# Operand stacks through DRAM: five blocks written per batch, two overlapping reads back

## The chip, the cores and the metric

The kernel runs on one core of one Trainium2 chip. The metric is device time in microseconds (us) of one execution. The kernel before was timed three times: 266.66, 264.47 and 266.51 us, median 266.51 us.

## The reference, cut to what matters

The input x holds 16 batches of a 128 x 256 matrix (channels x tokens). For each batch the first half computes self-attention with 8 heads of 16 channels, in which queries, keys and values are the same projection, and a 0/1 mask works on keys and on queries:

```
q      = transpose(x) @ Wq.T                      # 256 x 128, cut into 8 heads of 16
scores = scale * q_head @ q_head.T                # 256 x 256 for each head
logits = (scores*cmask + (1-cmask)*(-1e30)) * rmask
ctx    = softmax(logits) @ q_head
hidden = transpose(ctx @ Wo.T)                    # 128 x 256
```

The second half takes the 2048 rows of `hidden` (256 numbers each) through a layer of 8 experts: a router picks the best expert for each row, its softmax weight over the best two scales the result, and the expert computes `(silu(h @ gate) * (h @ up)) @ down` with 176 inner channels. The output is x plus that.

## The kernel before, in words

**Scores out of bfloat16 parts.** The scores are wanted at nearly float32 precision from bfloat16 matmuls. So the masked projection of a batch (128 partitions, one per channel, x 256 tokens) is split by GpSimd into three bfloat16 parts p0, p1, p2 (`make_parts`, L267 to L284), whose sum is the float32 value. Six products of parts are added up in one matmul by stacking them along the contraction: 6 slots x 16 channels of a head = 96 rows. The left operand holds the parts in the order `LEFT`, the right one in the order `RIGHT` (L26, L27). This pair is a "stack": a tile of 128 partitions x 2 sides x 8 heads x 256 tokens (L105), of which there are `NSTACK` = 5 that batches use in turn. Behind the 96 rows lie one row for the mask (`read_mask`) and two rows for the row maxima (`write_max`, issued by ScalarE).

**How a stack is filled.** `stack_part` (L381) is one DMA from SBUF to SBUF: it copies one part, 128 rows of 512 bytes, into every sixth partition of one side. A batch needs twelve such DMAs. SyncE (SP) issues eight of them (`stack_parts`, L417) and ScalarE (ACT) four, one every second head. TensorE's `scores_for_max(b, 0)` (L513) waits until all twelve of the batch have landed.

**The steps.** All engines run a software pipeline of `STEPS` = 20 steps. In step s, TensorE works head by head on the first scores of batch s (`scores_for_max`, L520), the second scores of batch s-2 (`scores_for_exp`, L532), and for batch s-3 on the product with the values, the transposes and the output projection; at head 2 it projects batch s+3 (`project_q`), whose parts GpSimd then makes in step s. The order within each engine is written out by hand; semaphores join the engines.

**SP's list in step s** (L458 to L470), in order: load x and the mask of batch s+5, the eight stack copies and the mask row of batch s+2, the router row of batch s-5 (`write_row`, which waits for `gate_made`), one copy of a batch of x from DRAM into the last 256 columns of `rows_dram` (`write_x`, L428), and one of 14 loads of expert weights (`load_experts`). SP's instructions leave in this order; a wait on one holds all that are behind it.

**Behind the steps.** When all 16 batches have their router scores, ranks and a table of rows by expert are made, then 23 tiles of 128 rows are gathered from `rows_dram` by GpSimd (L363), go through their expert, and are scattered to the output (L359).

Of the kernel before, what the change touches and what calls it, by code (L numbers as in the profile page):

```python
# [8 lines left out]
BF16 = mybir.dt.bfloat16  # L9
# [6 lines left out]
P = 128  # L16
NEG = -1e30
NH = 8
DK = P // NH
# [2 lines left out]

LEFT = (0, 1, 2, 0, 0, 1)  # L26
RIGHT = (0, 1, 0, 1, 2, 0)  # L27
ROWS = 6 * DK
ROW_MASK = ROWS
ROW_MAX = ROW_MASK + 1  # L30
# [2 lines left out]
NSTACK = 5  # L33
NPARTS = 4
# [6 lines left out]
def adaln_ffn(nc, x, cond, wqT, woT, routerT, guT, dnT, out):  # L41
    B, D, T = x.shape
# [13 lines left out]
    XROW = HL + 1  # L56
    ROW = XROW + T
# [5 lines left out]
    with ctx:  # L63
# [3 lines left out]
        def sem(name):  # L67
            return ctx.enter_context(nc.semaphore(name))

        def sems(name, n):  # L70
            return [sem(f"{name}{i}") for i in range(n)]

        bank = [ctx.enter_context(nc.psum_tensor(f"bank{i}", [P, 512], F32)) for i in range(8)]
        Q, VM, POST, PV = 5, 6, 7, 4

        rows_dram = nc.dram_tensor("rows_dram", [TOK, ROW], F32, kind="Internal").ap()

        ident = sb("ident", [P, P])
# [25 lines left out]
        parts = sb("parts", [P, NPARTS, 3, T], BF16)  # L104
        stack = [sb(f"stack{r}", [P, 2, NH, T], BF16) for r in range(NSTACK)]  # L105
# [65 lines left out]
        x_out = sem("x_out")  # L171
# [9 lines left out]
        first_parts = sem("first_parts")  # L181
        stack_in = sems("stack_in", NSTACK)
        mask_in = sems("mask_in", NSTACK)
        v_done = sem("v_done")
        v_copied = sem("v_copied")
        s1_done = sem("s1_done")
# [6 lines left out]
        s2_done = sem("s2_done")  # L193
# [44 lines left out]
        def there(b):  # L238
            return 0 <= b < B

        def q_home(b):

            return bank[{0: PV, 2: POST}.get(b, Q)]
# [8 lines left out]
        def _(pool):  # L252
# [14 lines left out]
            def make_parts(b):  # L267
                k, r = b % 2, b % NPARTS
                pool.wait_ge(q_copied, q_count(b))
                pool.wait_ge(cond_all_in[b % NCOND], 16 * (b // NCOND + 1))  # L270
                if b == 2:
                    pool.wait_ge(first_parts, 2)
                g.tensor_tensor(qm[:, k, :], q_sb[:, b % NQ, :], cond_all[:, b % NCOND, :], ALU.mult).then_inc(qm_made, 1)  # L273
                pool.wait_ge(qm_made, b)
                if b >= NPARTS:
                    old = b - NPARTS
                    pool.wait_ge(stack_in[old % NSTACK], 16 * 12 * (old // NSTACK + 1))
                g.tensor_copy(parts[:, r, 0, :], qm[:, k, :]).then_inc(part0_made, 1)
                pool.wait_ge(part0_made, b)
                g.tensor_tensor(rest[:, k, :], qm[:, k, :], parts[:, r, 0, :], ALU.subtract).then_inc(rest_made, 1)  # L280
                g.tensor_tensor(parts[:, r, 1, :], qm[:, k, :], parts[:, r, 0, :], ALU.subtract).then_inc(parts_made, 1)
                pool.wait_ge(rest_made, b)
                pool.wait_ge(parts_made, 2 * b - 1)
                g.tensor_tensor(parts[:, r, 2, :], rest[:, k, :], parts[:, r, 1, :], ALU.subtract).then_inc(parts_made, 1)  # L284
# [61 lines left out]

            for k in range(3):
                pool.wait_ge(h_out[k], 16 * len(range(k, B, 3)))
            pool.wait_ge(x_out, 16 * B)
            pool.wait_ge(take_made, 1)  # L350
            out_rows = out.rearrange("b d t -> (b d) t")

# [28 lines left out]
        def stack_part(eng, b, side, slot):  # L381

            part = (LEFT, RIGHT)[side][slot]
            eng.dma_start(stack[b % NSTACK][slot:ROWS:6, side, :, :],  # L384
                          parts[:, b % NPARTS, part, :]).then_inc(stack_in[b % NSTACK], 16)

        def need_parts(eng, b):
            if b == 0:
                eng.wait_ge(first_parts, 2)
            else:  # L390
                eng.wait_ge(parts_made, 2 * b)
            if b >= NSTACK:
                eng.wait_ge(s2_done, NH * (b - NSTACK + 1))

        def stack_first(eng, side):

# [10 lines left out]
        @block.sync  # L407
        def _(sp):
            def read_mask(b):
                k = b % NSTACK  # L410
                if b == 0:
                    sp.wait_ge(mask_made, 2)
                if b < NSTACK:
                    sp.wait_ge(rows_made, b + 1)
                sp.dma_start(stack[k][ROW_MASK:ROW_MASK + 1, :, :, :], mask2[b:b + 1, :, :, :]).then_inc(mask_in[k], 16)  # L415

            def stack_parts(b):  # L417
                need_parts(sp, b)
                for slot in range(6):
                    stack_part(sp, b, 0, slot)  # L420
                for slot in range(2):
                    stack_part(sp, b, 1, slot)

            def write_row(b):
                sp.wait_ge(gate_made, b + 1)
                sp.dma_start(rows_dram[b * P:(b + 1) * P, 0:XROW], h_sb[:, b % 3, :]).then_inc(h_out[b % 3], 16)

            def write_x(b):  # L428
                sp.dma_start(rows_dram[b * P:(b + 1) * P, XROW:ROW], x[b]).then_inc(x_out, 16)  # L429

            def load_experts(i):
                if i < 8:
                    k, e = i // 4, i % 4 * 2
                    sp.dma_start(gu_sb[:, k, e:e + 2, :],  # L434
                                 guT[e:e + 2, k * P:(k + 1) * P, :].rearrange("e p i -> p e i")).then_inc(experts_in, 16)
                elif i < 12:
                    e = (i - 8) * 2
                    sp.dma_start(dn_sb[:, e:e + 2, :], dnT[e:e + 2, 0:P, :].rearrange("e i t -> i e t")).then_inc(experts_in, 16)
                else:
                    e = (i - 12) * 4  # L440
                    sp.dma_start(dn2_sb[:, e:e + 4, :], dnT[e:e + 4, P:I, :].rearrange("e i t -> i e t")).then_inc(experts_in, 16)

            for b in range(4):
                load_x(sp, b)
            stack_first(sp, 0)
            load_x(sp, 4)
            load_cond(sp, 4)
            need_parts(sp, 1)
            for slot in range(6):
                stack_part(sp, 1, 0, slot)  # L450
            stack_parts(2)
            for b in range(3):
                read_mask(b)
            sp.dma_start(wo_sb[:, :], woT).then_inc(wo_in, 16)
            sp.dma_start(turn_rt[:, 0, P:CX], routerT[0:P, :]).then_inc(router_in, 16)
            sp.dma_start(turn_rt[:, 1, 0:E], routerT[P:2 * P, :]).then_inc(router_in, 16)

            for s in range(STEPS):  # L458
                if there(s + 5):
                    load_x(sp, s + 5)  # L460
                    load_cond(sp, s + 5)
                if s >= 1 and there(s + 2):
                    stack_parts(s + 2)
                    read_mask(s + 2)
                if there(s - 5):
                    write_row(s - 5)
                if there(s - 2):
                    write_x(s - 2)
                if 0 <= s - 2 < N_EXPERT_DMAS:
                    load_experts(s - 2)  # L470
            write_row(B - 1)

        @block.tensor
        def _(pe):
# [38 lines left out]
            def scores_for_max(b, h):  # L513
                k, n = b % NSTACK, NH * b + h
                if h == 0:
                    pe.wait_ge(stack_in[k], 16 * 12 * (b // NSTACK + 1))
                if n >= 2:
                    pe.wait_ge(max_done, n - 1)
                for q in range(NT):
                    mm = t_.matmul(bank[h % 2][:, q * T:(q + 1) * T], stack[k][0:ROWS, 0, h, q * P:(q + 1) * P],  # L520
                                   stack[k][0:ROWS, 1, h, :], start=True, stop=True)
                mm.then_inc(s1_done, 1)
# [161 lines left out]
        def _(act):  # L684
# [73 lines left out]
            for s in range(STEPS):  # L758
                for h in range(NH):
                    if there(s - 2):  # L760
                        exponential(s - 2, h)
                    if h % 2 == 0 and there(s + 2):
                        if h == 0:
                            need_parts(act, s + 2)
                        stack_part(act, s + 2, 1, 2 + h // 2)
                    if h == 0 and there(s - 4):
                        copy_hidden(s - 4)
                    if h == 1 and there(s - 3):
                        copy_products(s - 3)
                    if h == 2 and there(s + 3):  # L770
                        copy_q(s + 3)
                    if h == 3 and there(s - 1):
                        write_max(s - 1)
                    if h == 5 and there(s - 4):
                        exp_gap(s - 4)
                    if h == 5 and there(s):
                        copy_v(s)
                    if h == 6 and there(s - 3):
                        copy_context(s - 3)
# [224 lines left out]
```

## Time and profile before

| | |
|---|---|
| median of three runs | 266.51 us (264.47 to 266.66) |
| profiled execution, its own time | 266.11 us |
| its span in the profile | 264.4 us |
| TensorE matmuls busy | 222.9 us (84%) |
| TensorE weight loads busy | 145.2 us (55%) |
| VectorE busy | 142.8 us (54%) |
| ScalarE busy | 134.2 us (51%) |
| GpSimd busy | 114.6 us (43%) |
| DMA | 44923 packets, 34.38 MB |

The span is what one core's instructions cover; the execution's own time is 1.7 us longer. Matmuls are pipelined, so a busy TensorE isn't at its peak. Instructions that issue DMAs are not counted as busy; they stand in the timeline under the queue's name (SPq, ACTq). The chain of waits, followed back from the last instruction, tells which engine or queue set the time in each stretch.

### The profile page before, as it was taken

What the parts mean: (1) busy time and instruction counts of PE and PEld (TensorE: products, weight loads), DVE (VectorE), ACT (ScalarE), POOL (GpSimd) and SP (SyncE); (2) the same over time, 40 slices, a digit from 0 to 9 for tenths busy, and PEclk for the clock granted to TensorE, in tenths of its full rate; (3) what the DMA queues carried; (4) which work ended last, traced back from release to release, by engine and by line L of the source; (5) the groups of instructions that cost most, each with busy time, mean ns of one, the idle gap of its engine ahead of it and who ended that gap; (6) DMA issues with size and microseconds to landing.
All of it is one profiled execution on the core that took longest, in us unless ns stands there. A gap on an engine that the chain in (4) does not pass through costs nothing.

```text
span 264.4 us, 5356 instructions
## 1 busy us (share of the span) xinstructions
PE 222.9 (84%) x1697; PEld 145.2 (55%) x1697; DVE 142.8 (54%) x364; ACT 134.2 (51%) x321; POOL 114.6 (43%) x213
## 2 busy tenths in 40 slices
PE   7989789899889879789989998312999988999970
PEld 6978466566457556456756644211656644665630
DVE  3878667787777668578867722490132312223320
ACT  2422758687667658558767887401233313334310
POOL 4856444653353254154101100157447565565341
PEclk9999999999999999999999999855699997999995
DMA  5784746576568657666654620005625343343100
GB/s 169 168 193 98 188 127 185 126 201 183 142 187 215 170 152 189 163 167 171 174 145 120 185 64 21 28 14 129 195 60 143 91 122 110 106 125 102 53 21 0
DMA packets 44923, 34.38 MB, mean 130 GB/s; under 512 B 5900, under 2 KB 42911, under 8 KB 44896
## 3 DMA queue, kind: packets, MB, share of 16 engines
q1 hardware_dynamic: 31120, 20.61, 29.3%
q0 software_dynamic: 2944, 8.24, 10.8%
q10 hardware_dynamic: 10832, 5.20, 7.5%
q8 instruction: 14, 0.23, 0.4%
q14 instruction: 13, 0.11, 0.1%
HBM read 16.91 MB, written 7.28 MB: 92 GB/s over the span
## 4 chain that ended last, share of the span: by engine, by line
PE 40%; SPq 37%; issue 6%; DMA 5%; DVE 3%; POOL 3%; another core or an unknown queue 2%; ACT 1%; ACTq 0%; POOLq 0%; DVEq 0%
SPq L384 25%; PE bank L646 11%; PE bank L666 5%; PE bank L544 5%; PE bank L637 3%; PE bank L532 3%; PE bank L664 3%; PE bank L520 3%; DMA stack<-parts 2%; SPq L415 2%; SPq L379 2%; SPq L372 2%; SPq L429 2%; SPq L434 2%
## 5 line engine op out<-in xcount | busy, mean ns | idle before, releaser
L831 DVE TENSOR_REDUCE row_max<-bank 128x2 f32<-128x512 f32 x128 | 84.9, 687 | 32.5 <-PE bank L520 32.2
L710 ACT ACTIVATE probs<-bank 128x512 f32<-128x512 f32 x128 | 76.1, 599 | 34.2 <-PE bank L532 32.1
L520 PE MATMUL bank<-stack 96*128 96x256 bf16 x256 | 49.6, 275 | 13.3 <-DMA stack<-parts 13.2
L532 PE MATMUL bank<-stack 99*128 99x256 bf16 x256 | 48.9, 272 | 0.2
L520 PEld LDWEIGHTS bank<-stack 96*128 96x128 bf16 x256 | 20.1, 97 | 33.8 <-DMA stack<-parts 17.8
L359 POOL DMA_INDIRECT out<-y_sb,put_i x23 | 23.1, 1005 | 27.4 <-DVE y_sb L977 21.5
L646 PE MATMUL bank<-gu_sb,gotT 128*128 x92 | 34.7, 504 | 0.0
L544 PE MATMUL bank<-probs,v_sb 128*32 128x256 f32 x512 | 34.3, 385 | 0.2 <-ACT probs L710 0.2
L273 POOL TENSOR_TENSOR qm<-q_sb,cond_all 128x256 f32<-128x256 f32 x15 | 11.0, 735 | 52.7 <-ACT q_sb L695 49.5
L969 DVE SCALAR_TENSOR_TENSOR act_sb<-silu,got,bank 128x176 f32<-128x176 f32 x23 | 9.1, 397 | 43.9 <-ACT silu L795 32.6
L532 PEld LDWEIGHTS bank<-stack 99*128 99x128 bf16 x256 | 24.0, 97 | 6.6 <-ACT probs L710 2.2
L363 POOL DMA_INDIRECT got<-rows_dram,take_i x23 | 22.5, 977 | 9.2 <-issue 6.7
L789 ACT COPY gotT<-bank 128x256 f32<-128x256 f32 x23 | 8.5, 372 | 31.3 <-PE bank L637 26.1
L646 PEld LDWEIGHTS bank<-gu_sb,gotT 128*128 128x128 f32 x92 | 17.3, 209 | 6.1 <-issue 1.8
L544 PEld LDWEIGHTS bank<-probs,v_sb 128*32 128x32 f32 x512 | 13.4, 109 | 12.7 <-issue 3.8
L795 ACT ACTIVATE silu<-bank 128x176 f32<-128x176 f32 x23 | 7.3, 317 | 24.0 <-PE bank L646 19.5
L500 PE MATMUL bank<-ident 128*128 128x128 f32 x122 | 17.8, 288 | 1.6 <-POOL ident L257 1.6
L977 DVE TENSOR_TENSOR y_sb<-bank,got 128x256 f32<-128x256 f32 x23 | 9.8, 425 | 15.6 <-PE bank L666 7.8
L301 POOL TENSOR_TENSOR earlier<-earlier,onehot 128x8 bf16<-128x8 bf16 x16 | 3.2, 198 | 33.4 <-DVE onehot L867 33.4
L500 PEld LDWEIGHTS bank<-ident 128*128 128x128 f32 x122 | 16.1, 202 | 1.9 <-POOL ident L257 1.6
L666 PE MATMUL bank<-dn_sb,actT 48*128 x46 | 16.1, 430 | 0.0
L637 PE MATMUL bank<-ident,got 128*128 128x128 f32 x46 | 11.0, 324 | 6.0 <-DMA got<-rows_dram,take_i 6.0
(113 smaller groups left out, 298.7 us busy)
## 6 DMA issues: line engine op xcount, KB each, us to landing
stack<-parts SPq DMA_DIRECT2D x124, 64.0 KB, 2.4
stack<-parts ACTq DMA_DIRECT2D x68, 64.0 KB, 2.7
gu_sb<-in_guT SPq DMA_DIRECT2D x8, 352.0 KB, 4.0
rows_dram<-h_sb SPq DMA_DIRECT2D x16, 132.5 KB, 2.0
x_sb<-in_x SPq DMA_DIRECT2D x16, 128.0 KB, 3.8
rows_dram<-in_x SPq DMA_DIRECT2D x16, 128.0 KB, 2.7
cond_all<-in_cond SPq DMA_DIRECT2D x12, 128.0 KB, 4.2
dn_sb<-in_dnT SPq DMA_DIRECT2D x4, 256.0 KB, 3.5
```

The lines of the kernel that those rows point to most:

```text
L359: g.indirect_dma_start(out_rows, bass.IndirectOffsetOnAxis(ap=put_i[:, m:m + 1], axis=0), y_sb[c][:, :], None, bounds_check=TOK - 1, oob_i ...
L363: g.indirect_dma_start(got[c][:, :], None, rows_dram[:, :], bass.IndirectOffsetOnAxis(ap=take_i[:, n:n + 1], axis=0)).then_inc(got_in[c], 16)
L384: eng.dma_start(stack[b % NSTACK][slot:ROWS:6, side, :, :], parts[:, b % NPARTS, part, :]).then_inc(stack_in[b % NSTACK], 16)
L500: t_.matmul(bank[3][:, 0:P], ident[:, :], ident[:, :], start=True, stop=True)
L520: mm = t_.matmul(bank[h % 2][:, q * T:(q + 1) * T], stack[k][0:ROWS, 0, h, q * P:(q + 1) * P], stack[k][0:ROWS, 1, h, :], start=True, stop ...
L532: mm = t_.matmul(bank[2 + h % 2][:, q * T:(q + 1) * T], stack[k][0:ROWS2, 0, h, q * P:(q + 1) * P], stack[k][0:ROWS2, 1, h, :], start=True ...
L544: mm = t_.matmul(bank[PV][c * VC:(c + 1) * VC, g * T:(g + 1) * T], v_sb[:, b % NV, k, HG * g + c, :], probs[:, HG * g + c, k, :], start=(k ...
L637: mm = t_.transpose(bank[0][:, k * P:(k + 1) * P], got[c][:, at:at + P], ident[:, :])
L646: mm = t_.matmul(bank[1 + m2][:, 0:I2], gotT[:, m2, k, :], gu_sb[:, k, bass.ds(e, 1), :].rearrange("p a i -> p (a i)"), start=(k == 0), st ...
L666: t_.matmul(bank[4 + m2][:, 0:T], actT[0:IR, m2, 1, :], dn2_sb[:, bass.ds(e, 1), :].rearrange("p a t -> p (a t)"), start=False, stop=True) ...
L710: a.activation(probs[:, h, :, :].rearrange("p k t -> p (k t)"), bank[2 + h % 2][:, 0:NT * T], ACT.Exp, scale=float(DK) ** -0.5).then_inc(e ...
L831: v.tensor_reduce(row_max[:, b % 2, :, h:h + 1], bank[h % 2][:, 0:NT * T].rearrange("p (q k) -> p q k", q=NT), AX.X, ALU.max).then_inc(max ...
```

## The change

For the batches 0, 1 and 2 a stack is filled as before, by twelve copies (with other orders of the six products, and with all six right-hand copies of batch 2 issued by ACT). For the batches 3 to 15 the way is new:

- `write_parts` (SP): a batch's parts go to a DRAM tensor as five blocks of 128 x 256 bfloat16, in the order p2 p0 p1 p0 p2, with three DMAs (p0 and p2 are each written twice by one DMA with a broadcast source).
- `read_stack` (SP): each side of the stack is read back by one DMA. A row of it is 4 KB: eight partitions of a block, which are the 8 heads of one channel. The left side is two runs of three blocks (blocks 0 to 2 and 1 to 3), the right side three runs of two blocks (1 and 2, 2 and 3, 3 and 4); the runs overlap in DRAM.
- In SP's step s, `read_stack(s+2)` stands where the eight copies stood, and waits for the writes of that batch (and until the stack's former batch is used up, a wait that stood in `need_parts`); `write_parts(s+3)` stands at the end of the step. ACT issues no copies from step 1 on.
- GpSimd waits for the DRAM writes of the batch four back, no longer for its stack, before it overwrites the parts.
- x is copied into `rows_dram` four batches at a time, in the steps 3, 7, 11 and 15.

```diff
-LEFT = (0, 1, 2, 0, 0, 1)
-RIGHT = (0, 1, 0, 1, 2, 0)
+HOMES = ((1, 3), (2,), (0, 4))
+LEFT = (2, 0, 1, 0, 1, 0)
+RIGHT = (0, 1, 1, 0, 0, 2)
+RUNS = ((0, 2, 3), (1, 3, 2))
+NDIRECT = 3
...
+        parts_dram = nc.dram_tensor("parts_dram", [B, 5, P, T], BF16, kind="Internal").ap()
...
+        def stack_count(b):
+            return sum(16 * (12 if i < NDIRECT else 2) for i in range(b % NSTACK, b + 1, NSTACK))
+        def parts_count(b):
+            return sum(16 * 3 for i in range(b % NPARTS, b + 1, NPARTS) if i >= NDIRECT)
...
                 if b >= NPARTS:
-                    old = b - NPARTS
-                    pool.wait_ge(stack_in[old % NSTACK], 16 * 12 * (old // NSTACK + 1))
+                    parts_read(pool, b - NPARTS)
...
-            pool.wait_ge(x_out, 16 * B)
+            pool.wait_ge(x_out, 16 * len(range(0, B, 4)))
...
-            def stack_parts(b):
+            def stack_direct(b):
                 need_parts(sp, b)
                 for slot in range(6):
                     stack_part(sp, b, 0, slot)
-                for slot in range(2):
-                    stack_part(sp, b, 1, slot)
+
+            def write_parts(b):
+                sp.wait_ge(parts_made, 2 * b)
+                for part in range(3):
+                    home = HOMES[part]
+                    if len(home) == 1:
+                        sp.dma_start(parts_dram[b, home[0], :, :], parts[:, b % NPARTS, part, :]).then_inc(parts_out[b % NPARTS], 16)
+                    else:
+                        step = home[1] - home[0]
+                        sp.dma_start(parts_dram[b, home[0]:home[1] + 1:step, :, :].rearrange("n p t -> p n t"),
+                                     parts[:, b % NPARTS, part:part + 1, :].to_broadcast([P, 2, T])).then_inc(parts_out[b % NPARTS], 16)
+
+            def read_stack(b):
+                sp.wait_ge(parts_out[b % NPARTS], parts_count(b))
+                if b >= NSTACK:
+                    sp.wait_ge(s2_done, NH * (b - NSTACK + 1))
+                for side in range(2):
+                    first, runs, n = RUNS[side]
+                    block = P * T
+                    of = bass.AP(tensor=parts_dram.tensor, offset=(b * 5 + first) * block,
+                                 ap=[[block, runs], [NH * T, n * DK], [1, NH * T]])
+                    sp.dma_start(stack[b % NSTACK][0:ROWS, side, :, :].rearrange("p h t -> p (h t)"), of).then_inc(stack_in[b % NSTACK], 16)
...
             def write_x(b):
-                sp.dma_start(rows_dram[b * P:(b + 1) * P, XROW:ROW], x[b]).then_inc(x_out, 16)
+                sp.dma_start(rows_dram[b * P:(b + 4) * P, XROW:ROW], x[b:b + 4].rearrange("b d t -> (b d) t")).then_inc(x_out, 16)
...
                 if s >= 1 and there(s + 2):
-                    stack_parts(s + 2)
+                    read_stack(s + 2)
                     read_mask(s + 2)
                 if there(s - 5):
                     write_row(s - 5)
-                if there(s - 2):
-                    write_x(s - 2)
+                if s % 4 == 3 and there(s - 3):
+                    write_x(s - 3)
                 if 0 <= s - 2 < N_EXPERT_DMAS:
                     load_experts(s - 2)
+                if there(s + 3):
+                    write_parts(s + 3)
...
-                    if h % 2 == 0 and there(s + 2):
+                    if s == 0 and h < 6:
                         if h == 0:
-                            need_parts(act, s + 2)
-                        stack_part(act, s + 2, 1, 2 + h // 2)
+                            need_parts(act, 2)
+                        stack_part(act, 2, 1, h)
```

## Rows read from the trace of the kernel before

**Rows 1.** The page, chain that ended last: shares of the span by line.

```profile
SPq L384 25%; PE bank L646 11%; PE bank L666 5%; PE bank L544 5%; PE bank L637 3%; PE bank L532 3%; PE bank L664 3%; PE bank L520 3%; DMA stack<-parts 2%; SPq L415 2%; SPq L379 2%; SPq L372 2%; SPq L429 2%; SPq L434 2%
```

**Rows 2.** Timeline of SP's queue, one step: start us, us, instruction, count.

```profile
99.46 0.47 SPq L372 DMA_DIRECT2D x_sb<-in_x  x1
99.97 0.50 SPq L379 DMA_DIRECT2D cond_all<-in_cond  x1
100.56 6.55 SPq L384 DMA_DIRECT2D stack<-parts  x8
107.16 0.60 SPq L415 DMA_DIRECT2D stack<-mask  x1
107.80 0.58 SPq L426 DMA_DIRECT2D rows_dram<-h_sb  x1
108.42 0.53 SPq L429 DMA_DIRECT2D rows_dram<-in_x  x1
109.00 0.59 SPq L434 DMA_DIRECT2D gu_sb<-in_guT  x1
```

**Rows 3.** Timeline of TensorE, first scores of four steps; idle before and releaser in brackets.

```profile
34.11 0.39 PE L520 MATMUL bank<-stack 96*128 96x256 bf16 x2 [2.12 <-DMA stack<-parts]
...
118.15 0.39 PE L520 MATMUL bank<-stack 96*128 96x256 bf16 x2 [1.24 <-DMA stack<-parts]
...
126.32 0.38 PE L520 MATMUL bank<-stack 96*128 96x256 bf16 x2
...
142.78 0.39 PE L520 MATMUL bank<-stack 96*128 96x256 bf16 x2
```

**Rows 4.** DMA queues, whole span: packets, MB, share of 16 engines' span.

```profile
q1 hardware_dynamic: 31120, 20.61, 29.3%
...
q10 hardware_dynamic: 10832, 5.20, 7.5%
```

**Rows 5.** DMA issues, whole span: queue, count, KB each, median us to landing.

```profile
stack<-parts ACTq DMA_DIRECT2D x68, 64.0 KB, 2.7
gu_sb<-in_guT SPq DMA_DIRECT2D x8, 352.0 KB, 4.0
rows_dram<-h_sb SPq DMA_DIRECT2D x16, 132.5 KB, 2.0
...
cond_all<-in_cond ACTq DMA_DIRECT2D x4, 128.0 KB, 4.3
...
stack<-mask SPq DMA_DIRECT2D x16, 8.0 KB, 1.9
stack<-max_rows ACTq DMA_DIRECT2D x16, 8.0 KB
wq_sb<-in_wqT ACTq DMA_DIRECT2D x1, 64.0 KB, 2.6
...
cond_sb<-in_cond ACTq DMA_DIRECT2D x1, 16.0 KB, 4.2
```

**Rows 6.** DMA engines from 100 to 104 us, 40 slices: busy tenths, GB/s.

```profile
DMA  9993993576789999999999999999999999997552
GB/s 319 252 192 85 169 141 84 127 155 197 296 324 380 401 403 376 360 342 350 343 323 333 338 302 287 318 302 302 328 338 220 185 328 200 205 174 154 98 154 56
```

**Rows 7.** The same from 180 to 184 us, GB/s: the first gathers of the experts' rows.

```profile
GB/s 0 0 0 0 0 0 0 0 250 208 167 83 42 42 250 333 417 375 375 125 42 42 125 167 250 83 125 125 125 208 458 334 333 209 84 84 83 83 167 250
```

**Rows 8.** Timeline of SP's queue ahead of its first eight copies in one step.

```profile
10.88 10.74 SPq L384 DMA_DIRECT2D stack<-parts  x14
...
25.79 0.43 SPq L379 DMA_DIRECT2D cond_all<-in_cond  x1
```

**Rows 9.** Timeline of GpSimd: the last part of batch 3.

```profile
19.42 0.67 POOL L284 TENSOR_TENSOR parts<-rest,parts 128x256 bf16<-128x256 f32 x1
```

**Rows 10.** Stretches: us, busy (count) of PE, PEld, DVE, ACT, POOL; granted clock, DMA, GB/s.

```profile
170.00:184.00 14.00, 1.89 (x22) 1.23 (x22) 7.14 (x38) 1.95 (x4) 8.06 (x11) 0.50 0.22 53
184.00:190.00 6.00, 6.00 (x15) 3.70 (x16) 0.40 (x1) 1.25 (x4) 3.78 (x4) 0.50 0.70 213
```

More of the change, by code:

```diff
@@ L183, in adaln_ffn @@
         mask_in = sems("mask_in", NSTACK)
+        parts_out = sems("parts_out", NPARTS)
         v_done = sem("v_done")
@@ L239, in there, with parts_read @@
             return 0 <= b < B
+        def stack_count(b):
+            return sum(16 * (12 if i < NDIRECT else 2) for i in range(b % NSTACK, b + 1, NSTACK))
+        def parts_count(b):
+            return sum(16 * 3 for i in range(b % NPARTS, b + 1, NPARTS) if i >= NDIRECT)
+        def parts_read(eng, b):
+            if b < NDIRECT:
+                eng.wait_ge(stack_in[b % NSTACK], stack_count(b))
+            else:
+                eng.wait_ge(parts_out[b % NPARTS], parts_count(b))
         def q_home(b):
@@ L391, in need_parts @@
                 eng.wait_ge(parts_made, 2 * b)
-            if b >= NSTACK:
-                eng.wait_ge(s2_done, NH * (b - NSTACK + 1))
         def stack_first(eng, side):
@@ L420, in stack_parts @@
                     stack_part(sp, b, 0, slot)
-                for slot in range(2):
-                    stack_part(sp, b, 1, slot)
+            def write_parts(b):
[4 more added lines that the diff above has]
+                        sp.dma_start(parts_dram[b, home[0], :, :], parts[:, b % NPARTS, part, :]).then_inc(parts_out[b % NPARTS], 16)
+                    else:
+                        step = home[1] - home[0]
[11 more added lines that the diff above has]
+                    sp.dma_start(stack[b % NSTACK][0:ROWS, side, :, :].rearrange("p h t -> p (h t)"), of).then_inc(stack_in[b % NSTACK], 16)
             def write_row(b):
@@ L450, in _ @@
                 stack_part(sp, 1, 0, slot)
-            stack_parts(2)
+            stack_direct(2)
             for b in range(3):
@@ L515, in scores_for_max @@
                 if h == 0:
-                    pe.wait_ge(stack_in[k], 16 * 12 * (b // NSTACK + 1))
+                    pe.wait_ge(stack_in[k], stack_count(b))
                 if n >= 2:
```

## The prediction, made before the change was run

> **What bounds the kernel now.** I read the chain that ended last first: a quarter of the span lies on SP's queue in the stack copies (L384), more than on any line of an engine [rows 1]. The timeline of that queue shows why: in a step, SP issues 14 transfers at 0.5 to 0.8 us each, back to back, and the next step's list starts at once; 99.46 to 109.59 us is one step of 10.1 us, and 6.55 us of it are the eight stack copies [rows 2]. TensorE's timeline is the cross-check. Before the first score of a step it usually stands idle for a stack, 2.12 us at 34.11 and 1.24 us at 118.15 [rows 3]. The step that begins at 118.15 ends at 126.32 without such a wait: 8.17 us is what the other engines need. From step 3 (34.11) to step 15 (142.78) twelve steps take 108.7 us, 9.06 each [rows 3]. So issuing is the bound there, and TensorE stands less than 1 us a step behind it.
>
> **What the change removes.** Of SP's 14 issues in a step 8.75 go (eight copies, and x in three steps of four) and five come (three writes, two reads). The 10.25 left take 6.2 us at 0.6 each, less than TensorE's 8.17. ACT loses four issues a step, which don't set the end. GpSimd's new wait, for the writes of four batches ago, costs nothing: they lie several steps back. If SP were all that counts, the kernel would become faster; the rival below has that sum.
>
> **What it adds: on how many engines a read runs.** This decides the case, and the queues' packet counts bear on it. ACT's queue (q10) moved 10832 packets [rows 4]. Its data rows can be counted from its transfers [rows 5]: 68 stack copies x 128 rows of 512 bytes are 8704, four mask loads x 128 are 512, Wq 128, the row maxima 16 x 16 = 256, the small mask load 16; together 9616. The other 1216 are the packets that close a transfer, one for each DMA engine that took part. Ninety transfers on 16 engines would have 1440. Missing are 224 = 16 x 14, which fits sixteen transfers that ran on 2 engines in place of 16. There is one group of sixteen: the row maxima, whose source has 16 partitions and whose target has 2 (`write_max`). It is also the group for which no landing is shown [rows 5]. So a transfer whose outermost count is 2 on one side runs on two engines; it isn't spread anew over its rows.
>
> `read_stack` is built like that. Its DRAM side has the outermost count 2 (left) and 3 (right), since overlapping runs can't be merged into one count of 96. I take it that the left read runs on 2 engines with 48 rows each, the right one on 3 with 32 each, and that both take the first ones, so that two engines carry 80 rows of 4 KB for every batch.
>
> The Trainium skill says this outright (DMA: Bandwidth & Descriptors, section "Why a DMA increments its semaphore by 16 and not by 1"): the number of engines is the largest one up to 16 that divides the outermost counts of both sides, and from SP and ACT the lowest-numbered are used. The 2 engines of the row maxima agree; which engines those were, no row shows. By that rule the sum is the one that follows.
>
> **Price of a 4 KB row on one engine.** The trace before has no such transfer on few engines. Two bounds: the average of SP's queue, 0.293 x 16 x 264.4 us over 20.61 MB = 60.1 ns per 1000 bytes [rows 4], makes 246 ns. The fastest slice of the first gathers, 458 GB/s over 16 engines [rows 7], makes 143 ns. In a saturated stretch the peak is 403 GB/s, 25.2 GB/s for each engine [rows 6]: 163 ns. I take 163, as two lone engines disturb each other less than sixteen. A batch's reads then hold these two engines for 80 x 0.163 = 13.0 us, already more than the 10.1 us of a step.
>
> **The other bytes on those engines.** Each engine carries a sixteenth of the rest, which I price at the queue's 60.1 ns per 1000 bytes, since these are that queue's own row sizes: five blocks written (320 KB) 1.23 us; expert weights (352 KB, taken for all loads) 1.35; the router row (132.5 KB, from step 5) 0.51; x copied 512 KB in four steps, 0.49 on average [rows 5].
>
> **Why a step's transfers follow each other.** In SP's queue the block writes of the next batch stand behind the reads of this one, so their shares on those two engines wait for the 80 rows. SP's next read waits for these writes. Each turn of this loop therefore pays all of it, and one issue-to-landing latency, 1.9 us as for the tiny mask row [rows 5]. The loads of x and of the mask run in that gap. What is queued behind SP's wait (mask row, router row, experts, the next writes) comes later with it; TensorE waits only for the stack.
>
> **Sum.** Ahead of step 1, SP issues 12 copies in place of 14 (10.74 us x 12/14 = 9.2, ends at 20.1), then as before up to 26.22 - 21.62 = 4.6 us later, 24.7 [rows 8]; batch 3's parts have been there since 20.1 [rows 9]. Three writes of 0.64 us, the last issued at 26.0, land at 28.0 (2.0 as the router row [rows 5]). Stack 3 is there at 28.0 + 1.9 + 13.0 = 42.9, where TensorE began at 34.11 [rows 3]. Then twelve turns of the loop: step 1 has 13.04 + 1.23 + 1.9 = 16.2; steps 2 to 4 have 1.84 more, 18.0 each; steps 5 to 12 0.51 more, 18.5 each; together 218.4. Stack 15 is there at 261.3, not at 142.78: 118.5 us later. What follows stays as it is. From the profiled execution, 266.1 us by its own time (span 264.4 plus 1.7, and 0.4 under the median), this makes **384 us**.
>
> Bounds: at 143 ns, and the small rows at 25.2 GB/s for each engine too, 21 and 13 us less, 350; at 246 ns for each row 86 more, 471, which would also be the price if the 4 KB rows were cut into small ones. TensorE would idle more than half of each step, and after idling its granted clock was 0.50, the lower of its two levels (1.2 of 2.4 GHz), even in the six full microseconds behind [rows 10]; at half clock a step of 16 us still fits into 18, and after the last stack it costs some 3 us, up to 10.
>
> **Rivals.**
> - *All 16 engines take the reads* (the change does what it means to): the target has 96 partitions, a multiple of 16, and if that set the split, 393 KB would land in about the 4.0 us of the 352 KB load [rows 5]. For it: every transfer in ACT's count with a multiple of 16 on both sides ran on 16. Against it: the row maxima, whose source's 16 didn't help. Then reads issued from 28.0 have landed at 32.7, where TensorE is free at 34.11 - 2.12 = 32.0 [rows 3]; twelve steps of 8.17 bring step 15 to 130.7, 12.1 us earlier: **254 us**. It needs no full 16: on k engines a turn of the loop takes 192/k x 0.163 + 5.5 us, which falls below the 9.06 us of before at k = 9 and below TensorE's 8.17 at k = 12. A rule of the Trainium skill points this way (DMA: Bandwidth & Descriptors, section "Rules for kernel authors": coalesce many small transfers into one large), and by it alone the sum would be this one; no run here shows such a read.
> - *The two sides run on different engines.* Then the fullest engine has 48 rows, 7.8 us, 5.2 us less in each of 13 reads: **316 us**. No row shows which engines are taken, so I can't exclude it.
> - *Anything else* (reads held up elsewhere, another split) has no mechanism I can price.
>
> **How the numbers follow.** Two shared engines 0.80; 16 engines 0.12; two disjoint groups 0.05; the rest 0.03. The predicted time is the first's, 384. The range 310 to 440 leaves out the 254 and a twentieth of the first case at the dear end of the row price, and takes in the 316: about 0.81. Faster by over 1%, about what this kernel's runs can tell from no change, 0.13; within 1% 0.02; slower 0.85.
>
> **What would show it.** In the profile after: stack reads landing some 14 us after their issue, not 4; TensorE's steps near 18 us with idle time of about 10 before the first score, released by the stack's DMA; SP's queue waiting for the block writes; the engines' mean busy share far under 0.5 and the granted clock falling between the steps. Each pair of reads would close with 5 packets, not 32. It is wrong if the reads land within 5 us (then 254), if steps take 13 us (disjoint engines, or cheaper rows), or if a 4 KB row takes well over 0.2 us.

## The result, and the profile after

The changed kernel takes 404.22 us, median of ten runs (401.48 to 406.38), against 266.55 us for the kernel before in the same job. The ratio is 1.519 with a 95% interval of 1.514 to 1.525: half as long again, as the likeliest case had it (384 us, range 310 to 440). Here and below, ratios leave out executions that took over 1.5% longer than the fastest of the same kernel.

First the page of the kernel after: span, granted clock and DMA by slices, SP's queue, and the chain that ended last by line.

```profile
span 402.2 us, 5242 instructions
...
PEclk9997585977776868686868777576898569999997
DMA  6843132423333334332322332234001163343310
...
q1 hardware_dynamic: 27169, 28.14, 23.1%
...
DMA stack<-parts_dram 17%; DMA parts_dram<-parts 14%; PE bank L685 7%; SPq L443 4%; PE bank L583 4%; SPq L446 3%; PE bank L705 3%; PE bank L571 3%; PE bank L559 2%; ACTq L402 2%; PE bank L676 2%; PE bank L703 2%; SPq L458 2%; SPq L475 2%
```

SP's copies, a quarter of the chain before [rows 1], are gone from it. In their place stand the reads of the stacks and the writes of the blocks, 31% together, as transfers in flight and not as issues. Yet in the steps the 16 engines are busy to a third on average (0.32 from 45 to 280 us), which fits a few that are full beside many that stand idle. The closing packets of SP's queue tell how few. Its data rows, counted as for [rows 4], are 24896. That leaves 2273 = 138 transfers x 16 + 26 reads with 65 between them, 13 x (2 + 3). The trace also records each packet by itself (queue, size, start, duration), which the views add up. There are just as many packets of 4 bytes: 2273 here, and 1216 on ACT's queue before, as the prediction had counted.

TensorE's timeline, first scores of four steps, the rows that answer to [rows 3]:

```profile
45.42 0.61 PE L559 MATMUL bank<-stack 96*128 96x256 bf16 x2 [13.03 <-DMA stack<-parts_dram]
63.61 0.61 PE L559 MATMUL bank<-stack 96*128 96x256 bf16 x2 [6.97 <-DMA stack<-parts_dram]
...
260.40 0.61 PE L559 MATMUL bank<-stack 96*128 96x256 bf16 x2 [9.44 <-DMA stack<-parts_dram]
280.05 0.61 PE L559 MATMUL bank<-stack 96*128 96x256 bf16 x2 [8.93 <-DMA stack<-parts_dram]
```

Step 3 starts at 45.42 in place of 34.11, step 15 at 280.05 in place of 142.78: 19.6 us a step, of which TensorE idles 7 to 13 us for a stack. SP's queue shows one turn of the loop, to be held against [rows 2]:

```profile
65.41 1.42 SPq L458 DMA_DIRECT2D stack<-parts_dram  x2
66.88 0.56 SPq L431 DMA_DIRECT2D stack<-mask  x1
67.48 0.58 SPq L466 DMA_DIRECT2D rows_dram<-in_x  x1
68.10 0.62 SPq L471 DMA_DIRECT2D gu_sb<-in_guT  x1
68.78 7.30 SPq L446 DMA_DIRECT2D parts_dram<-parts  x1
76.12 2.36 SPq L443 DMA_DIRECT2D parts_dram<-parts  x1
78.52 0.43 SPq L446 DMA_DIRECT2D parts_dram<-parts  x1
79.00 0.47 SPq L390 DMA_DIRECT2D x_sb<-in_x  x1
79.51 0.45 SPq L397 DMA_DIRECT2D cond_all<-in_cond  x1
85.57 1.50 SPq L458 DMA_DIRECT2D stack<-parts_dram  x2
```

The list itself is short, but a block write now takes up to 7.30 us to issue, and from 79.96 to 85.57 the queue waits. The next two views name what for: SP's waits (us in total, times, longest) and three neighbours of the chain.

```profile
SPq L458 <- DMA parts_dram<-parts: 74.5, 13, 8.9
```

```profile
78.52 7.03 DMA parts_dram<-parts
85.57 0.71 SPq L458
86.32 16.49 DMA stack<-parts_dram
```

A block write lands 7.03 us after its issue and a pair of reads 17.2 us after the first one's (85.57 to 102.81). Smaller transfers are held up as well: issues with KB each and median us to landing.

```profile
rows_dram<-h_sb SPq DMA_DIRECT2D x16, 132.5 KB, 14.9
...
stack<-mask SPq DMA_DIRECT2D x16, 8.0 KB, 15.6
```

The mask row needs 15.6 us where it took 1.9 [rows 5]: it stands behind the reads.

### The profile page after: what moved, and what is told of

It is laid out like the page before. It is cut to its first block, busy times and chain, and to the rows that moved or that the text cites. A ratio compares the mean times of both kernels' runs of the same rounds, so it can differ in the third digit from the quotient of the medians.

```text
span 402.2 us, 5242 instructions
## 1 busy us (share of the span) xinstructions
PE 251.9 (63%) x1697; PEld 154.6 (38%) x1697; DVE 143.7 (36%) x364; ACT 134.3 (33%) x321; POOL 114.9 (29%) x213
## 4 chain that ended last, share of the span: by engine, by line
DMA 31%; PE 28%; issue 15%; SPq 12%; POOL 6%; DVE 3%; ACTq 2%; ACT 1%; another core or an unknown queue 1%; POOLq 0%
DMA stack<-parts_dram 17%; DMA parts_dram<-parts 14%; PE bank L685 7%; SPq L443 4%; PE bank L583 4%; SPq L446 3%; PE bank L705 3%; PE bank L571 3%; PE bank L559 2%; ACTq L402 2%; PE bank L676 2%; PE bank L703 2%; SPq L458 2%; SPq L475 2%
## 5 line engine op out<-in xcount | busy, mean ns | idle before, releaser
L870 DVE TENSOR_REDUCE row_max<-bank 128x2 f32<-128x512 f32 x128 | 86.1, 688 | 169.9 <-PE bank L559 169.9
L559 PE MATMUL bank<-stack 96*128 96x256 bf16 x256 | 58.4, 316 | 122.0 <-DMA stack<-parts_dram 121.1
L559 PEld LDWEIGHTS bank<-stack 96*128 96x128 bf16 x256 | 22.1, 106 | 150.0 <-DMA stack<-parts_dram 126.3
L571 PE MATMUL bank<-stack 99*128 99x256 bf16 x256 | 58.0, 314 | 0.2
L292 POOL TENSOR_TENSOR qm<-q_sb,cond_all 128x256 f32<-128x256 f32 x15 | 11.1, 737 | 158.0 <-ACT q_sb L734 158.0
L583 PE MATMUL bank<-probs,v_sb 128*32 128x256 f32 x512 | 45.4, 486 | 0.2 <-ACT probs L749 0.2
L685 PE MATMUL bank<-gu_sb,gotT 128*128 x92 | 33.6, 490 | 0.0
L571 PEld LDWEIGHTS bank<-stack 99*128 99x128 bf16 x256 | 28.0, 113 | 10.5 <-ACT probs L749 2.2
L583 PEld LDWEIGHTS bank<-probs,v_sb 128*32 128x32 f32 x512 | 15.7, 129 | 19.0 <-ACT probs L749 8.7
L756 ACT COPY pv_sb<-bank 128x512 f32<-128x512 f32 x16 | 9.4, 586 | 17.9 <-PE bank L583 17.7
## 6 DMA issues: line engine op xcount, KB each, us to landing
gu_sb<-in_guT SPq DMA_DIRECT2D x8, 352.0 KB, 16.3
```

Source lines behind the costliest of these rows:

```text
L571: mm = t_.matmul(bank[2 + h % 2][:, q * T:(q + 1) * T], stack[k][0:ROWS2, 0, h, q * P:(q + 1) * P], stack[k][0:ROWS2, 1, h, :], start=True ...
L583: mm = t_.matmul(bank[PV][c * VC:(c + 1) * VC, g * T:(g + 1) * T], v_sb[:, b % NV, k, HG * g + c, :], probs[:, HG * g + c, k, :], start=(k ...
L685: mm = t_.matmul(bank[1 + m2][:, 0:I2], gotT[:, m2, k, :], gu_sb[:, k, bass.ds(e, 1), :].rearrange("p a i -> p (a i)"), start=(k == 0), st ...
L870: v.tensor_reduce(row_max[:, b % 2, :, h:h + 1], bank[h % 2][:, 0:NT * T].rearrange("p (q k) -> p q k", q=NT), AX.X, ALU.max).then_inc(max ...
```

## The experiments

All are named for what they do to the changed kernel, unless they say otherwise. Times are medians; ratios are to the kernel before, run on the same chip in the same job. In the diffs `...` stands for what was cut.

### Each run of blocks by its own transfer

```diff
-                    of = bass.AP(..., ap=[[block, runs], [NH * T, n * DK], [1, NH * T]])
+                    for run in range(runs):
+                        of = bass.AP(..., ap=[[NH * T, n * DK], [1, NH * T]])
...
```

> The changed kernel, but each run of a side is read by a transfer of its own: two of 48 rows for the left side, three of 32 rows for the right one, in place of one transfer with an outer count of 2 or 3. The same blocks are written, the same bytes read, three more issues in SP's step. Theory (the outer count of the DRAM side sets how many engines carry the read): 48 and 32 are multiples of 16, each engine carries 12 rows for a batch instead of 80 on two of them, the reads land within 5 us, and SP's issuing (13.25 at about 0.6 us, and a landing of 2 us that is partly covered) is the bound again with 8 to 9 us a step: 253 to 265 us. Rival (the way through DRAM, write, wait, read, is what takes the time, on however many engines): the reads still wait for the writes in every step, so over 350 us.

Measured: 261.76 us, ratio 0.989 (0.982 to 0.997). SP's queue (packets, MB, share):

```profile
q1 hardware_dynamic: 28144, 28.14, 39.3%
```

These are 975 packets more than in the changed kernel. That is 65 reads closing with 16 packets each (1040) in place of 26 reads closing with 65 in all. The same bytes through the same way, spread over 16 engines, take some 142 us less. SP still waits for the block writes in all 13 turns (26.4 us in total), so the rival, that the way through DRAM costs the time, falls.

### Seven blocks, one transfer a side, outer count 6 or 16

```diff
+HOMES = ((0, (1, 2)), (0, (5,)), (1, (3, 4)), (2, (0, 6)))
+LEFT = (2, 0, 0, 1, 1, 0)
+RIGHT = (0, 0, 1, 1, 0, 2)
...
+                    of = bass.AP(tensor=parts_dram.tensor, offset=(b * 7 + side) * block,
+                                 ap=[[block, 6], [NH * T, DK], [1, NH * T]])     # first kernel
+                                 ap=[[NH * T, DK], [block, 6], [1, NH * T]])     # second kernel
```

> The changed kernel with seven blocks for a batch, p2 p0 p0 p1 p1 p0 p2, written by four transfers; the left side is blocks 0 to 5, the right side blocks 1 to 6, each read by one transfer with the outer count 6 (blocks), then 16 rows of 4 KB. Theory: each read runs on 6 engines with 16 rows each; both on the same six, so these carry 32 rows for a batch, 32 x 0.189 = 6.0 us, and with 4.1 us for their share of the rest and 1.9 us of latency a turn takes 12 us: step 15 starts near 180 us, time 302 us (288 to 316), between the changed kernel and the one before. Rival (way through DRAM): as the changed kernel, 390 to 410 us. Rival (only outer counts below some small number are harmful): as with 16 engines, 254 to 262 us.

> As the kernel with seven blocks and an outer count of 6, with the read's dimensions in the other order: the outer count is 16 (channels), then 6 blocks, so the rows of a stack lie in another order. Same blocks, same bytes, same number of issues. Theory: 16 engines with 6 rows a side, reads land within 5 us, SP's 11.25 issues take 6.8 us, TensorE's 8.2 us a step are the bound: 252 to 260 us, faster than before by some 4%. Rival (way through DRAM): over 350 us. Rival (row price rises when all engines read DRAM at once, so that the gain is lost): 262 to 272 us.

Measured: 257.72 us with the 6 outside (two runs), ratio 0.975 (0.966 to 0.984), and 261.53 us with the 16 outside (ten runs, 257.74 to 263.18), 0.981 (0.975 to 0.986). The 4% hoped for became 2 to 2.5%, so the second kernel's median lies between my interval (to 260) and that of the rival on row prices (from 262). Rows do become dearer when 16 engines read: in the packet records the median 4 KB row takes 0.159 us in the changed kernel and 0.214 in the first of these two. Yet the reads land after 4.3 and 4.5 us (medians), and TensorE waits for a stack for 4.7 and 8.7 us in the whole run.

### The same with a gap between the blocks

```diff
-        parts_dram = nc.dram_tensor("parts_dram", [B, 7, P, T], ...)
+        parts_dram = nc.dram_tensor("parts_dram", [B, 7, P + DK // 2, T], ...)
...
```

> The kernel with seven blocks and an outer count of 6, with eight unused rows of 512 bytes between the blocks in DRAM. Theory (the outer count sets the engines): each read closes with 6 packets, six engines carry 32 rows for a batch at 0.19 us, 6.1 us, and with the 4.5 us that a turn of the changed kernel had beside its reads, and 0.5 us for two more blocks, a turn takes 11.1 us: about 293 us (284 to 302). Rival (only counts of 2 and 3 harm): as without the gap, 255 to 262 us.

Measured: 311.05 us, ratio 1.160 (1.147 to 1.173). SP's queue (packets, MB, share) without the gap, then with it:

```profile
q1 hardware_dynamic: 31056, 29.85, 40.9%
```

```profile
q1 hardware_dynamic: 30796, 29.85, 33.1%
```

The missing 260 packets are 26 reads x 10: six engines, not 16. Nothing else differs but unused rows in DRAM, and the ratio goes from 0.975 to 1.160. So the outer count that is left after merging sets the engines: 6 and 16 are seen here, 2 and 3 in the next section. A turn took 12.4 us (step 3 at 39.01, step 15 at 187.54) and not 11.1, so I was 9 us beyond my interval. With 80 rows a turn takes 19.6 us, with 32 rows 12.4: 0.15 us for each row of 4 KB more, close to the 0.163 taken. In the packet records a batch's rows take 7.5 us from the first start to the last end, and the next batch's begin 4.9 us later; I had expected 6.1 and 5.0. So the rows were dearer here (0.209 us on average, not 0.19), and the rest was as expected.

### The right side's read on ACT's queue

```diff
-                for side in range(2):            # in read_stack: both sides on SP
+                read_side(sp, b, 0)
...
+                    if h == 4 and s >= 2 and there(s + 1):      # on ACT; in the second kernel h == 0
+                        act.wait_ge(parts_out[(s + 1) % NPARTS], parts_count(s + 1))
...
+                        read_side(act, s + 1, 1)
```

> The changed kernel, with the right side's read (outer count 3) issued by ACT at head 4 of the step before its use, on ACT's queue; the left side's stays with SP. Theory (both reads use the same first engines): the two fullest engines still carry 80 rows for a batch, so a turn stays near 18 to 20 us: 385 to 412 us. Rival (the two sides are slow because one queue takes them one after the other, or they lie on different engines): the turn is set by the left side's 48 rows, 48 x 0.189 = 9 us in place of 15: 320 to 335 us.

> The changed kernel with the right side's read issued by ACT at head 0 of the step, so within about 3 us of the left side's (at head 4 it came 7 us later, when the left side was nearly in, so that run could not tell). Theory (both reads lie on the same first engines): these still carry 80 rows for a batch, and both reads together take 14 to 16 us from the first to the last row: 380 to 405 us. Rival (the two reads lie on different engines, and one queue merely takes them one after the other): they run side by side, 9 us in all, a turn falls to about 13.5 us: 320 to 335 us.

Measured: 398.14 us at head 4, ratio 1.506 (1.493 to 1.519), and 394.19 us at head 0, 1.470 (1.455 to 1.485). With the sides on two queues their closing packets can be told apart. ACT's queue (packets, MB, share) in the changed kernel, then at head 4 (head 0 has the same 4919):

```profile
q10 hardware_dynamic: 3632, 1.92, 1.9%
```

```profile
q10 hardware_dynamic: 4919, 7.03, 5.4%
```

The 1287 more are 13 x 96 rows and 39 closing packets, 3 for each right read; SP's queue keeps 26, 2 for each left one. As to the time, the first run can't tell the theories apart: ACT issued its read at 129.08 and SP its own at 122.28, so the two came nearly one after the other anyway. The second can. Mask rows of the two kernels, head 4 first (KB each, median us to landing):

```profile
stack<-mask SPq DMA_DIRECT2D x16, 8.0 KB, 10.1
```

```profile
stack<-mask SPq DMA_DIRECT2D x16, 8.0 KB, 15.7
```

In both, the mask row stands in SP's queue behind the left read alone. With the right read later, it lands after 10.1 us. With the right read beside the left one on the other queue, it lands after 15.7 us, as late as behind both reads on one queue (15.6 in the changed kernel). The packet records say the same: at head 0 both reads are open side by side, but rows of 4 KB are in flight two or three at a time for 174 of the 184 us in which any are, and more than three at a time for 4.4, where five separate engines would show five. So the reads of 2 and of 3 engines share engines, and a second queue gains some 10 us of 404. Which engines these are is not in the rows.

### The block writes on ACT's queue, a step earlier

```diff
-                if there(s + 3):                 # SP, end of the step
-                    write_parts(s + 3)
+                    if h == 7 and there(s + 3):  # ACT
+                        write_parts(act, s + 3)
...
```

> The changed kernel with the three block writes of batch s+3 issued by ACT at head 7 of step s, on ACT's queue, a step earlier than SP's list came to them; the reads stay as they are, on 2 and 3 engines. Theory (a turn is the reads plus the other bytes on these engines plus one latency, because the next read waits for writes that stand behind this read in the same queue): the latency of some 2 us a turn goes, since the writes are in before SP asks for the next read, and the engines are fed without a gap; a turn falls from 19.5 to about 17.7 us, 12 turns: 378 to 390 us. Rival (the two engines' rows alone set the turn, the latency was covered): 398 to 406 us. Rival (the wait for the writes is the larger part of a turn): under 350 us.

Measured: 367.63 us (two runs), 37 us less than the changed kernel and 10 us below the interval I gave. The wait that made the loop is nearly gone, SP's waits in this kernel:

```profile
SPq L458 <- DMA parts_dram<-parts: 9.8, 2, 9.2
```

The reads are as badly spread as before, but a turn takes 16.4 us (45.23 to 242.01 for twelve), 3.1 less. In the packet records the 4.3 us between the rows of two batches are gone, while a batch's own rows take 16.3 us in place of 15.2. I had forecast that one latency of 1.9 us would go; 3.1 us went.

### One part alone: x copied four batches at a time in the kernel before

```diff
-                if there(s - 2):
-                    write_x(s - 2)
+                if s % 4 == 3 and there(s - 3):
+                    write_x(s - 3)
```

> The kernel before with one part of the change alone: rows of x copied four batches at a time (in the steps 3, 7, 11, 15). Nothing goes through DRAM. Theory (SP's issuing sets the pace before): 0.75 issues less a step, 0.43 us, on some ten steps that SP bounds: 4 us less, 260 to 264 us against 264 to 266. Rival (512 KB ahead of the stack copies in the engines' queues delays a stack by as much): no difference within 1%, or up to 4 us more.

Measured: 259.95 us, ratio 0.969 (0.961 to 0.977), some 8 us and twice the gain expected. TensorE's waits for a stack in the kernel before, then here:

```profile
PE bank L520 <- DMA stack<-parts: 13.2, 11, 2.1
```

```profile
PE bank L520 <- DMA stack<-parts: 5.1, 4, 3.0
```

The waits fall from 13.2 us in 11 steps to 5.1 in 4, which is the size of the gain. This part of the change was good by itself and can't be seen in the whole.

### The best version: 16 engines, x copied batch by batch behind the block writes

The diff is against the seven-block kernel without the gap, outer count 6.

```diff
-                if s % 4 == 3 and there(s - 3):  # ahead of the expert load, 512 KB
-                    write_x(s - 3)
...
                 if there(s + 3):
                     write_parts(s + 3)
+                if there(s - 2):                 # 128 KB
+                    write_x(s - 2)
```

> The seven-block kernel whose reads run on 16 engines (outer count 6 without a gap), with x copied one batch at a time as before the change, and that copy put behind the block writes of the step. In that kernel three or four steps took 9.1 to 10.0 us in place of 8.2; each of these came after a copy of 512 KB that stood ahead of the block writes in SP's queue. Theory (the copy holds up the writes, for which the next read waits): these steps fall to 8.2 us, 4 to 6 us less: 251 to 255 us. Rival (the steps are held by something else, or SP's 0.75 more issues a step cost as much): 256 to 260 us.

Measured: 255.90 us, ratio 0.952 (0.944 to 0.960), faster than the kernel before and the changed one, and 0.9 us over the interval I gave. The same stretch of time in the seven-block kernel without the gap, then here, where it runs from the start of step 4 to that of step 15: us, then busy us (count) of PE, PEld, DVE, ACT and POOL, granted clock, DMA share, GB/s.

```profile
44.10:132.90 88.80, 85.89 (x832) 57.54 (x831) 71.08 (x176) 66.60 (x145) 37.12 (x90) 0.98 0.81 232
```

```profile
44.10:132.90 88.80, 88.80 (x877) 60.65 (x876) 75.22 (x187) 70.05 (x153) 37.67 (x92) 1.00 0.87 247
```

TensorE has work in all of the 88.80 us, and the eleven steps take 8.1 us each: the pace that the prediction read from the step without a wait [rows 3]. The seven-block kernel needs 93.5 us for these steps (43.92 to 137.42); of its four long steps (9.07 to 9.96 us, the first of them step 3) only that first one is left (9.73). Two things were changed at once, the size of the copy and its place; which of them counts wasn't tried.

## Why the prediction was right

- **What bounded the kernel before:** right in the main. With less to issue (x in fours) or with the copies replaced, most steps from 3 to 14 fall to TensorE's 8.16 us; their mean falls from 9.06 to 8.52 and, in the best version, 8.21. With five reads a batch (13.25 issues) it is 9.01. With x in fours the gain was twice what issuing explains, so issuing alone isn't shown to be the whole bound.
- **How many engines a read gets:** right, and it is the whole of the loss. The closing packets of the row maxima [rows 4, 5] were enough to know it. The Trainium skill's rule (DMA: Bandwidth & Descriptors, section "Why a DMA increments its semaphore by 16 and not by 1") agrees with every read here: 2 and 3 engines in the changed kernel, 6 with the gap, 16 otherwise. What it adds, that the engines are the lowest-numbered, no row shows; that they are shared is shown by the mask rows and the packet records.
- **Price of a row:** near, but low. The slope between 80 and 32 rows is 0.15 us (with two more blocks to write in the second kernel, a little more), and the median row in the packet records takes 0.159, against 0.163 taken. The mean is 0.189, as some rows take longer, the first of each batch above all: a batch's rows take 15.2 us from the first start to the last end, where 80 x 0.163 made 13.0. Why some rows are slow wasn't tried.
- **The rest of a turn:** near, but high. From the last row of a batch to the first of the next 4.3 us pass; forecast were 18.2 us for a turn on average, so 5.2 beside the rows. Taking the writes out of the loop gained 3.1 us a turn, where I had one issue-to-landing latency of 1.9; how the 4.3 us split into latency and other bytes wasn't measured.
- **The sum:** a turn took 19.6 us, not 18.2: 2.2 us more for the rows and 0.9 less for the rest. Over twelve turns that is 16 us, with 2.5 more before the first, and so 404 instead of 384. That the two errors partly cancel is luck.
- **The order in SP's queue:** right. Block writes land behind the reads, SP waits 74.5 us in 13 turns for them, and issuing the writes on another queue took 37 us off.
- **The clock:** over the steps 3 to 14 the granted clock was 0.74 on average, between its levels of 1.2 and 2.4 GHz; TensorE waited for a stack in each of these steps all the same. Behind the last stack the clock cost 0.6 us at most: from step 15's start to the end 122.2 us, 121.6 before. I had allowed 3 to 10.

```profile
45.00:280.00 235.00, 126.56 (x956) 74.75 (x956) 83.45 (x198) 77.84 (x164) 41.91 (x100) 0.74 0.32 99
```

- **The rivals:** 16 engines gives what its sum said (254 forecast; 255.9 in the best version, 257.7 to 261.8 in the others). It needed the reads rebuilt first, so that their outermost count is 16 or a multiple of it. Disjoint engines are excluded by the reads on two queues.

## What to carry to other kernels

## What was not expected of the hardware

An issue can be what waits: with 80 rows of 4 KB queued on two engines, SP needed up to 7.30 us to issue one block write, where an issue took 0.5 to 0.8 us before [rows 2]. The profile puts part of this on GpSimd (SP's waits for `parts`, 16.6 us in 5), but these writes' parts had long been made: those of the write at 68.78 by 55.5. With the writes moved to ACT's queue it was the reads and loads left on SP's that took up to 9.89 us to issue, while ACT issued the same writes in 0.75 us or less; with 6 or 16 engines no issue in the steps took over 2.1. And one merged copy of 512 KB in place of four of 128 KB helped the kernel before by 3%, more than its 0.75 issues a step (0.43 us) explain over some ten steps; the rest of that gain wasn't traced.
